# A graph network kernel: six fixed aggregation units a window with dense steps between them, and a gather ring freed in one increment for five slots

## The diff under test

The ring gets 7 slots of four tiles. Each window has six units at fixed places in the program, whose waits are on constants, and a loop for the others (9 units on average, so about three); that loop has one-hot buffers of its own, in halves of two tiles. The dense steps of the window before (in the third layer, of the window two before) lie between the six units. Each unit of the loop frees one slot; the sixth unit, which comes after the loop, frees five slots in one increment. VectorE waits itself for the gathered data before it makes a one-hot matrix. There are two PSUM banks for the sum in place of one, and two for the products in place of three; the addition of the node's own row goes from TensorE to VectorE, and the relu to the copy of the transposed window. The gathers become 4872 in place of 4836.

```diff
-TILES = 2
-RING = 13
-UNIT = 2
+TILES = 4
+RING = 7
+STATIC = 6
+HALF = 2
...
-        ps_out = ps("ps_out", [128, 512])
+        ps_out = [ps(f"ps_out{i}", [128, 512]) for i in range(2)]
         ps_tr = ps("ps_tr", [128, 512])
-        ps_y = [ps(f"ps_y{i}", [128, 512]) for i in range(3)]
+        ps_y = [ps(f"ps_y{i}", [128, 512]) for i in range(2)]
...
-            def onehot_unit(l, w, pos):
-                n = dve.snap(((steps * l if l else 0) + pos + w) * UNIT)
-                col = dve.snap((pos % UNITS) * (TILES * UNIT))
-                for u in range(UNIT):
-                    dve.wait_ge(onehot_used, n + (u + 1))
-                    nc.vector.tensor_tensor(
-                        onehot[u][:, :, :],
-                        targets[:, bass.ds(col + u * TILES, TILES)].unsqueeze(2).broadcast_to([128, TILES, WIN]),
-                        nodes_now[:, :].unsqueeze(1).broadcast_to([128, TILES, WIN]),
-                        ALU.is_equal).then_inc(onehot_ready, 1)
...
+            def set_nodes(l, w):
+                if w < NW:
+                    nc.vector.tensor_scalar(nodes_now[w % 2][:, :], iota_win[:, :], win_base[:, w:w + 1], None,
+                                            ALU.add).then_inc(nodes_set, 1)
+            def unit(l, w, i):
+                if i == STATIC - 1:
+                    more_units(l, w)
+                k = (l * NW + w) * STATIC + i
+                if i == STATIC - 1:
+                    pos = dve.snap(read_int(dve, LAST + w, LAST_TOP))
+                    dve.reg_mov(start, pos)
+                else:
+                    pos = dve.snap(whole_number(start, LAST_TOP) + i)
+                dve.wait_ge(chunks_ready, pos + landed)
+                col = dve.snap((pos % UNITS) * TILES)
+                if k >= 2:
+                    dve.wait_ge(onehot_used, k - 1)
+                if i == 0:
+                    dve.wait_ge(nodes_set, l * NW + w + 1)
+                onehots(onehot[i % 2][:, :, :], WIN, nodes_now[w % 2][:, :], col, TILES).then_inc(onehot_ready, 1)
+            def more_units(l, w):
+                first = dve.snap(whole_number(start, LAST_TOP) + (STATIC - 1))
+                with dve.Fori(first, dve.snap(first + read_int(dve, MORE + w, UNITS))) as pos:
+                    n = whole_number(done, MORE_TOP)
+                    dve.wait_ge(chunks_ready, pos + landed)
+                    col = dve.snap((pos % UNITS) * TILES)
+                    for h in range(2):
+                        dve.wait_ge(more_used[h], n)
+                        apart(dve)
+                        onehots(onehot_more[h][:, :, :], WIN, nodes_now[w % 2][:, :],
+                                dve.snap(col + h * HALF), HALF).then_inc(more_ready[h], 1)
+                    dve.reg_mov(done, dve.snap(n + 1))
+            def summing(l, w):
+                dve.wait_ge(base_loaded[w % 2], 16 * (l * (NW // 2) + w // 2 + 1))
+                dve.wait_ge(onehot_used, (l * NW + w + 1) * STATIC)
+                if 1 <= l * NW + w <= 2 * NW:
+                    dve.wait_ge(tr_done, NW + l * NW + w)
+                nc.vector.tensor_tensor(h_sum[:, :], ps_out[w % 2][0:WIN, 0:D],
+                                        base_in[w % 2][:, :], ALU.add).then_inc(summed, 1)
+            def layer(l, body, tail):
+                nonlocal landed
+                landed = dve.snap(passes * (l * CHUNKS) + 1)
+                dve.reg_mov(start, 0)
+                set_nodes(l, 0)
+                for w in range(NW):
+                    prev = window(w - 1) if w else None
+                    unit(l, w, 0)
+                    unit(l, w, 1)
+                    if prev:
+                        summing(l, w - 1)
+                    set_nodes(l, w + 1)
+                    body(window(w), prev, lambda i: unit(l, w, i))
+                summing(l, NW - 1)
+                with dve.Fori(0, passes) as _:
+                    dve.sem_inc(slots_free, 1)
+                tail(window(NW - 1))
...
-            def scatter(l, cur, first, last):
-                w, parity, turn = cur
-                free = {0: (h_ready, 0), 1: (h_ready, NW), 2: (tanh_ready, 0)}[l]
-                if not (isinstance(w, int) and w == 0):
-                    pe.wait_ge(free[0], w + free[1])
-                elif l:
-                    pe.wait_ge(h_ready, l * NW)
-                def unit(pos, start, frees):
-                    n = pe.snap(((steps * l if l else 0) + pos + w) * UNIT)
-                    for u in range(UNIT):
-                        ch = pos * UNIT + u
-                        pe.wait_ge(chunks_ready, ch + (layer_positions * l + 1) if l else ch + 1)
-                        slot = pe.snap((ch % RING) * (TILES * D))
-                        pe.wait_ge(onehot_ready, n + (u + 1))
-                        for j in range(TILES):
-                            mm = nc.tensor.matmul(ps_out[0:WIN, 0:D], onehot[u][:, j, :],
-                                                  ring[:, bass.ds(slot + j * D, D)],
-                                                  start=(start and u == 0 and j == 0), stop=False)
-                            if frees and u == 0 and j == 0:
-                                mm.then_inc(slots_free, UNIT)
-                        mm.then_inc(onehot_used, 1)
-                unit(first, True, False)
-                with pe.If(last > first):
-                    with pe.Fori(first + 1, last + 1) as pos:
-                        unit(pos, False, True)
-                pe.wait_ge(base_loaded[parity], turn * 16 + (16 + l * 16 * (NW // 2)))
-                nc.tensor.matmul(ps_out[0:WIN, 0:D], ident[0:WIN, 0:WIN], base_in[parity][:, :],
-                                 start=False, stop=True).then_inc(out_done, 1)
...
+            def add_tile(w, lhsT, slot, j, first=False, last=False):
+                return nc.tensor.matmul(ps_out[w % 2][0:WIN, 0:D], lhsT,
+                                        ring[:, bass.ds(slot + j * D, D)], start=first, stop=last)
+            def unit(l, w, i):
+                last = i == STATIC - 1
+                if last:
+                    more_units(l, w)
+                    pe.reg_mov(start, read_int(pe, LAST + w, LAST_TOP))
+                k = (l * NW + w) * STATIC + i
+                slot = pe.snap(((whole_number(start, LAST_TOP) + (0 if last else i)) % RING) * (TILES * D))
+                if i == 0 and l * NW + w >= 2:
+                    pe.wait_ge(summed, l * NW + w - 1)
+                pe.wait_ge(onehot_ready, k + 1)
+                for j in range(TILES):
+                    mm = add_tile(w, onehot[i % 2][:, j, :], slot, j, i == 0 and j == 0, last and j == TILES - 1)
+                    if last and j == 0:
+                        mm.then_inc(slots_free, STATIC - 1)
+                mm.then_inc(onehot_used, 1)
+            def more_units(l, w):
+                already = whole_number(done, MORE_TOP)
+                off = pe.snap(whole_number(start, LAST_TOP) + (STATIC - 1) - already)
+                end = pe.snap(already + read_int(pe, MORE + w, UNITS))
+                with pe.Fori(already, end) as n:
+                    slot = pe.snap(((n + off) % RING) * (TILES * D))
+                    for h in range(2):
+                        pe.wait_ge(more_ready[h], n)
+                        for j in range(HALF):
+                            mm = add_tile(w, onehot_more[h][:, j, :], slot, h * HALF + j)
+                            if h == 0 and j == 0:
+                                mm.then_inc(slots_free, 1)
+                        mm.then_inc(more_used[h], 1)
+                pe.reg_mov(done, end)
+            def layer(l, body, tail):
+                pe.reg_mov(start, 0)
+                for w in range(NW):
+                    body(window(w), window(w - 1) if w else None, lambda i: unit(l, w, i))
+                tail(window(NW - 1))
+            def output_transposed(phase, win):
+                pe.wait_ge(summed, (phase - 1) * NW + win[0] + 1)
+                transform(phase, win, h_sum)
...
-            def phase1(cur, prev):
+            def phase1(cur, prev, unit):
                 w = cur[0]
+                unit(0)
+                unit(1)
+                if prev:
+                    output_transposed(1, prev)
+                unit(2)
                 pe.wait_ge(xhat_ready, w + 1)
                 for k in range(K):
                     last = nc.tensor.transpose(ps_a[:, k * WIN:(k + 1) * WIN], xhat[:, k * 128:(k + 1) * 128],
                                                ident[0:WIN, 0:WIN])
                 last.then_inc(mixT_done, 1)
+                unit(3)
                 if prev:
                     products(1, prev, (1, 0))
                 pe.wait_ge(xhatT_ready, w + 1)
                 for m in range(K):
                     for k in range(K):
                         last = nc.tensor.matmul(ps_b[:, m * WIN:(m + 1) * WIN], Wx[:, k, m * 128:(m + 1) * 128],
```

(137 more changed lines are left out.)

346 lines of the change are left out of this document (178 added, 168 removed).

## The program it belongs to

```python
def _rgcn_layer(x, W, root, bias, src, dst, seg):        # seg = edge_type * N_NODES + dst
    agg = jax.ops.segment_sum(x[src], seg, num_segments=N_REL * N_NODES)
    agg = agg.reshape(N_REL, N_NODES, -1)
    return jnp.einsum('rnd,rde->ne', agg, W) + x @ root + bias
...
xn = _layernorm(x, axis=-1)
x = x + gnn(xn)            # relu, relu, sigmoid(_rgcn_layer), three layers
      + mix(xn)            # softmax attention over 8 heads, then gelu(h2 @ W1 + b1) @ W2
x = x + moe(_layernorm(x)) # 8 experts of 256x256, top 2 by a router; all 8 are computed
```

## Baseline

| what | value |
|---|---|
| median of 3 runs | 9750.88 us (9724.26 to 9759.56) |
| the profiled execution, its span | 9714.92 us, 9713.2 us |
| PE (TensorE) busy | 6243.4 us, 64% |
| DVE (VectorE) busy | 2243.0 us, 23% |
| ACT (ScalarE) busy | 1100.7 us, 11% |
| POOL (GpSimd) busy | 4737.1 us, 49%, of it 4678.9 us in 4836 gathers |
| granted TensorE clock, mean | 0.772 of full |
| DMA | 900.35 MB, mean 93 GB/s |

### Profiler output for the unedited kernel

How to read it: one execution, slowest core, us unless ns; L and a number is a source line. 1 busy time by engine, 2 the same in 40 slices (tenths; PEclk the granted TensorE clock), 3 DMA queues, 4 the chain that set the end, 5 groups by cost and what they waited for, 6 DMA issues and landing times.

```text
span 9713.2 us, 95192 instructions
## 1 busy us (share of the span) xinstructions
PE 6243.4 (64%) x23187; PEld 4204.7 (43%) x23187; DVE 2243.0 (23%) x6474; ACT 1100.7 (11%) x2854; POOL 4737.1 (49%) x4958
## 2 busy tenths in 40 slices
PE   5865665666566666666666666665666666666666
PEld 2433343333334344444444444444544444554545
DVE  2321111111111122222222222222222222222223
ACT  1110000000000010000111111100111111111111
POOL 0125555555555545555445444555455554444544
PEclk9987777777777677777777777777777777777778
DMA  4443333333333333333333333333222222222222
GB/s 122 133 128 101 102 100 100 101 99 99 102 98 103 97 92 94 99 96 95 94 95 96 95 95 95 97 96 97 74 78 76 75 75 74 75 74 73 75 74 64
DMA packets 357144, 900.35 MB, mean 93 GB/s; under 512 B 95972, under 2 KB 182732, under 8 KB 338090
## 3 DMA queue, kind: packets, MB, share of 16 engines
q0 software_dynamic: 232128, 634.17, 22.6%
q10 hardware_dynamic: 116050, 257.82, 8.9%
q1 hardware_dynamic: 8662, 4.78, 0.2%
HBM read 704.42 MB, written 192.01 MB: 92 GB/s over the span
## 4 chain that ended last, share of the span: by engine, by line
PE 42%; issue 26%; another core or an unknown queue 23%; DVE 4%; DMA 2%; ACT 2%; DVEq 1%; ACTq 0%; POOL 0%; POOLq 0%
PE ps_out L1151 24%; PE ps_y L1112 7%; PE ps_y L1325 3%; PE ps_b L1336 2%; DMA x_in<-in_x_dram 2%; PE ps_c L1336 2%; DVE onehot L831 1%; PE ps_out L1164 1%; PE ps_tr L1267 1%; DVE acc L1031 0%; PE ps_tr L1090 0%; DVEq L831 0%; PE ps_b L1201 0%; ACT gT L695 0%
## 5 line engine op out<-in xcount | busy, mean ns | idle before, releaser
L428 POOL DMA_INDIRECT ring<-table,gather_idx x4836 | 4678.9, 968 | 4382.3 <-PE ps_out L1151 2344.3
L1151 PE MATMUL ps_out<-ring,onehot 128*125 x10848 | 3450.8, 470 | 2911.6 <-issue 2049.8
L1151 PEld LDWEIGHTS ps_out<-ring,onehot 128*125 128x125 f32 x10848 | 2296.1, 227 | 4052.6 <-issue 3691.3
L831 DVE TENSOR_TENSOR onehot<-targets,nodes_now 128x250 f32<-128x250 f32 x2712 | 1133.1, 421 | 5362.7 <-remote 3060.5
L1112 PE MATMUL ps_y<-W,hT 128*125 128x512 f32 (+1 forms) x3000 | 1314.1, 586 | 22.4 <-DVE y_stage L721 20.2
L1112 PEld LDWEIGHTS ps_y<-W,hT 128*125 128x125 f32 x3000 | 578.2, 200 | 596.4 <-issue 525.2
L1325 PE MATMUL ps_y<-hT,big 128*128 128x125 f32 x3200 | 421.4, 281 | 0.0
L1325 PEld LDWEIGHTS ps_y<-hT,big 128*128 128x128 f32 x3200 | 414.2, 197 | 15.2
L444 ACT COPY y_stage<-ps_y 125x512 f32<-125x512 f32 x450 | 263.9, 586 | 953.6 <-PE ps_y L1112 895.3
L408 POOL TENSOR_TENSOR rstd<-mv,neg_half 125x1 f32<-125x1 f32 x100 | 55.0, 550 | 547.4 <-DVE mv L804 472.2
L1336 PE MATMUL ps_b<-big,gT 128*125 128x256 f32 x800 | 226.8, 407 | 107.7 <-ACT gT L695 86.7
(11 more groups left out here) (170 smaller groups left out, 2726.2 us busy)
## 6 DMA issues: line engine op xcount, KB each, us to landing
table<-y_stage ACTq DMA_DIRECT2D x150, 1008.0 KB
ring<-table,gather_idx POOLq DMA_INDIRECT x4836
base_in<-table ACTq DMA_DIRECT2D x150, 125.0 KB
table<-y_stage ACTq DMA_DIRECT2D x150, 117.0 KB
x_in<-in_x_dram ACTq DMA_DIRECT2D x100, 125.0 KB
xn_in<-xn_scratch ACTq DMA_DIRECT2D x100, 125.0 KB
xn_scratch<-xn_in ACTq DMA_DIRECT2D x50, 125.0 KB
res_scratch<-res_win ACTq DMA_DIRECT2D x50, 125.0 KB
```

The source lines that it names most:

```text
L428: nc.gpsimd.indirect_dma_start(ring[:, c * D:(c + 1) * D], None, table[l], bass.IndirectOffsetOnAxis(ap=gather_idx[:, tile:tile + 1].bitca ...
L831: nc.vector.tensor_tensor(onehot[u][:, :, :], targets[:, bass.ds(col + u * TILES, TILES)].unsqueeze(2).broadcast_to([128, TILES, WIN]), no ...
L1151: mm = nc.tensor.matmul(ps_out[0:WIN, 0:D], onehot[u][:, j, :], ring[:, bass.ds(slot + j * D, D)], start=(start and u == 0 and j == 0), st ...
```

## Measured

The kernel now needs 10.3% more time.

| | before | after |
|---|---|---|
| median, us | 9745.56 (9724.26 to 9761.04, 8 runs) | 10747.72 (10730.65 to 10762.5, 8 runs) |
| ratio to before, 95% interval | | 1.103 (1.1015 to 1.1044) |
| profiled span, us | 9713.2 | 10716.4 |
| granted TensorE clock, mean | 0.772 | 0.774 |

A forecast was written before the change was run, and what follows sets the result against it. The loop of gather and aggregation was taken to bound the kernel, with the dense stretch added to it. Sum: 9751 - 2344 (gathers' wait) + 45 (more gathers) + 300 (give-back) = 7752 us; predicted 7750 us, range 7100 to 8700 us.

The forecast's parts named there:

- The bottleneck and the pace of a gather: In each window's tail, the loop of gather and aggregation bounds the kernel; GpSimd gathers at 1.25 us a tile, 0.95 busy.
- Five units and dense steps take 22 to 30 us: After the five slots come free: 10 us for five units plus an estimated 12 to 20 us of dense work.
- Most of the 2344.3 us in which gathers waited for TensorE goes: In the dense stretch, 25 us of gathering from five freed slots covers most of GpSimd's wait; 2344 us subtracted.
- The slow tail that I can't fully explain I leave as it is: TensorE nearly idle with gathers running, kept unchanged; if it and 672.2 us of other waits shrink, the time nears 7200 us.
- The give-back of 300 us: Where TensorE reaches the loop after the 25 us of gathering are spent: 2 us a window, 300 us added.
- 45 us for more gathers: On GpSimd, 36 more gathers add 45 us.
- The rival: Freeing in fives makes TensorE wait in fixed units, clock stays low, units and dense steps double: near 10700 us; slower 0.06.

## Looking back

### Why the prediction was wrong

The forecast was 7750 us (7100 to 8700), a gain of a fifth; measured were 10747.72 us against 9745.56 us before, a ratio of 1.103.

**The main cause.** While GpSimd issues indirect gathers without a break, 1.25 us each, what TensorE has finished by the records reaches the other engines some 20 us late, most of it only when the run of gathers ends. The change frees five slots by one increment, which with the three that the loop frees just before licenses a run of 32 gathers, 40 us, and it has moved the dense steps, where one engine waits for another at each step, under that run. They stall until it ends. Then the ring is full, and GpSimd stands still while TensorE catches up. Gathers and dense steps take turns where they were to overlap. The number that shows it: with the change kept whole and only a wait for landing added before every second slot, so that a run has at most 8 gathers, the kernel takes 0.8918 of the time of before in place of 1.103, although those waits are 1952.1 us. (The two ratios are from two chips, each against the kernel before on its own.) Its delay from the transposes to their increment is 0.28 us in the median, against 21.4 us.

**The bottleneck and the pace of a gather: right.** The forecast took the loop of gather and aggregation as what bounds the kernel, and 1.25 us a gather. It is still 949 ns and 0.30 us to the next, and GpSimd's pauses account for the loss: 979 us more idle time before gathers, 34 us for 36 more of them, 1003 us more span.

**"Five units and dense steps take 22 to 30 us": the step that failed.** The term was built from the durations of instructions (1.94 us a unit, 12 to 20 us of dense work), with each signal between engines taken as prompt. The stretch took 47.9, 53.1 and 57.1 us in the three layers. With one gather in four left in, it took 21.7, 29.7 and 30.1 us, at 5991.84 us for the kernel. So the durations had been read correctly, and they hold only where the gathers don't run unbroken. The kernel before had given just such durations: its dense stretch ran while GpSimd stood still or had just started.

**"Most of the 2344.3 us in which gathers waited for TensorE goes": wrong in consequence.** It became 3823.3 us. The 25 us of gathering that five slots give are spent long before a stretch of 48 to 57 us ends, 297 pauses of 12.9 us in place of 420 of 5.6 us. That wait had looked like pure loss; it had protected the dense steps.

**"The slow tail that I can't fully explain I leave as it is": where it could have been seen.** In the kernel before TensorE was nearly idle late in each window while gathers ran, and 23% of the chain had no known releaser. Both are the same effect: signals of matmuls sent at the 17th or a later gather of a run took 6.87 us in the median there. The change didn't leave that tail beside the dense steps; it put the dense steps into it. An unexplained row was carried over as a constant, and it was the term that decided.

**The give-back of 300 us and 45 us for more gathers: the first far too small, the second about right.** The give-back was for TensorE reaching the loop 2 us late in each of 150 windows; it comes 18 to 27 us later than the upper bound of 30 us. The 36 more gathers cost 34 us of busy time.

**The rival had the size by coincidence, with another reason.** It said that the freeing in fives makes TensorE wait inside the fixed units, that the clock then stays at its lower level, and that windows of some 67 us give 10700 us. Stretch (some 55 us), window (62.4 to 71.7 us) and time came out so. The lower clock isn't what does it: the mean granted clock is 0.774 against 0.772 before, and the kernel with one gather in four, at 0.971, has 5191.3 us of TensorE time where the change has 5936.2, so by this estimate the clock is worth some 745 us, 5 us a window, of the 23 to 27 us by which the stretch is too long. Idle time is the rest. The chance of 0.06 for slower was too small, as the share of the chain that nobody had explained was 2234 us.

**The rival reason after the result, that slots are just freed too late,** is half true. With each fixed unit freeing its own slot the kernel takes 8462.96 us, 0.8692 of before, the fastest of those that gather everything. But the kernel that keeps the late increment and only breaks the runs after eight gathers also gets below before (0.8918), with only 238.3 us of GpSimd's waiting for TensorE left, and one whose gathers wait for no slot at all (they fill slots that nobody reads, and TensorE reads zeros) has TensorE busy 323.57 of 2185 us while they run and 471.19 of 500 us when they have ended. Freeing one by one works because it limits itself: an increment that is held stops the gathers too, the stop lets it through, and a gather stands in a run of 16 in the median in place of 32. In that kernel time without a known releaser is still 41% of the chain (3461 us), beside 35% (3751 us) in the change, and the median delay behind the transposes is 2.64 us: the late signals are shorter, not gone. A share of the chain is not a price.

**It isn't the bytes.** Gathers that bring a quarter of each row, as many as ever, give 10803.38 us and a delay of 22.2 us.

**It isn't the loading of code, nor a general slowness of signals.** The change and the kernels with waits for landing load the same 3.11 MB in 190 packets of one instruction queue (2.16 MB before), and are 386 us faster and 0.211 of the time of before faster than it, and VectorE's own signals stay at 0.36 us in the median where TensorE's take 21.8 us.

How long a signal takes: the Trainium skill, "TensorE: Matmul & The Clock Gate", section "The cost: per-tile semaphore tail", puts the tail of small matmuls that are packed into one array, from their end to their increments, at 25 + 4.7 x tiles + 26.3 x increments, in ns; for one tile and one increment that is an estimate of 56 ns. No matmul here is packed so. The trace of the kernel before has 0.28 us in the median between the start of the transposes and their increment, which leaves room for such a tail; the trace of the change has some 21 us more, and the measurement decides.

The Trainium skill, "DMA: Bandwidth & Descriptors", section "Anatomy of one DMA — SWDGE (gpsimd) path", has about 2.0 us + bytes / 436e3 for one DMA; for the 128 KB of a gather that makes an estimate of 2.3 us. The waits for landing that were added took 3652.3 / 1205 = 3.0 us and 1952.1 / 590 = 3.3 us, each for the last of four gathers, which is near.

**What stays open:** where the signals are held. The traces show late effects of work that its records show done; whether the increments are delayed, or the matmuls' real ends, which are modelled in the records, no run here tells apart. Nor does one separate the length of a run from the number of gathers that have not landed, or show whether each fixed unit's own increment and short runs together give more. Where in a run the price begins can be read in part: in the kernel before 1% of the matmuls' signals sent at the first four gathers of a run come after more than 1.5 us, 52% at the fifth to eighth and 86% at the ninth to twelfth; with runs of at most eight gathers in the changed kernel it is 3% and 55%. So eight is short enough to win, and was not shown to be the best length.

### What to carry to other kernels

Where a kernel issues GpSimd's indirect gathers back to back, compare a matmul's end with the start of what waits for it, inside a run of gathers and outside; if it is 0.3 us outside and some 20 us inside, no step that hands work from TensorE to another engine should be put under a long run, and a wait for landing every 8 gathers can pay for itself (1952 us of waits, and still 11% faster than before). Free buffers one by one, not five at once (0.8692 of the time of before in place of 1.103): a credit is also a license to run unbroken. Time with "no known releaser" in the part of the trace that a change moves work into is to be explained before the sum is made, as durations read next to an idle GpSimd don't hold beside a busy one.

### What the runs showed of the hardware that was not expected

- In one run of 32 gathers of the changed kernel (3059.83 to 3098.95 us), effects of matmuls that the records show finished came 20 to 23 us late, one of them 10.9 us; the last of them was through 6.1 us after the start of the last gather. Over a whole trace the median from the transposes' start to their increment was 21.4 us with the change, 0.28 us when runs were of at most 4 or 8 gathers or one gather in four was issued, and 2.64 us when a gather stood in a run of 16 in the median.
- Only TensorE's signals were late: at the 17th or a later gather of a run the median was 21.8 us for TensorE, 0.36 us for VectorE and 0.59 us for ScalarE.
- It depends on the gathers issued, not on bytes: 230.21 MB read in place of 709.15 MB left the time at 10803.38 us.
- With gathers that depend on nothing, increments of transposes came 45 to 77 us late, TensorE's busy share fell to 15%, and its granted clock to 0.54; when they had ended, it was 94% busy at 1.00 within the same kernel.
- A pause of 3.0 to 3.3 us is enough to let the held signals through: added pauses of 1952.1 us in all made the kernel 19% faster than the change by the ratios to before (0.8918 / 1.103 = 0.81).
